# Sign pieces dealt out by the kind of item in the slot, and half of the first output projection moved ahead of the last eighth of the feed-forward

**Profile.** One profiled execution on the slowest core, in us unless ns is written; L12 is line 12 of the kernel. 1 busy time (PEld: TensorE's weight loads), 2 busy tenths in 40 slices (PEclk: granted clock), 3 DMA queues, 4 the chain that ended last, 5 costly groups with the idle time before them and its releaser, 6 DMA issues.

```text
span 5040.9 us, 63454 instructions; the slowest of 8 cores (5009.3 to 5040.9 us)
## 1 busy us (share of the span) xinstructions
PE 4653.6 (92%) x21076; PEld 2086.6 (41%) x21504; DVE 4208.0 (83%) x2437; ACT 3232.4 (64%) x3022; POOL 524.8 (10%) x889
## 2 busy tenths in 40 slices
PE   6989978899998899999999999999999999999999
PEld 3434433344443344444444444444444444444434
DVE  7876468788997899899899999999999999989800
ACT  5655578899996898699689456456446446533311
POOL 1111100000001000100100111110110010011111
PEclk9999989999999999999999999999999999999999
DMA  9877988888668767766866688543453453369976
GB/s 240 198 173 166 224 214 198 209 201 207 217 208 246 224 202 229 241 207 204 254 214 202 216 186 183 160 134 117 138 138 117 134 142 117 130 171 193 186 139 101
DMA packets 317056, 930.11 MB, mean 185 GB/s; under 512 B 47040, under 2 KB 112320, under 8 KB 307008
## 3 DMA queue, kind: packets, MB, share of 16 engines
q0 software_dynamic: 123200, 422.63, 37.6%
q1 hardware_dynamic: 193536, 503.38, 31.9%
HBM read 787.33 MB, written 251.27 MB: 206 GB/s over the span
## 4 chain that ended last, share of the span: by engine, by line
PE 60%; ACT 11%; DMA 11%; issue 9%; DVE 8%; SPq 0%; ACTq 0%; DVEq 0%; POOL 0%; POOLq 0%
PE PG L861 53%; PE PY L911 5%; DVE xb L1071 3%; DMA dnf<-early 3%; DMA guf<-early 3%; ACT early L1252 2%; DMA zsp<-stage 2%; ACT dA L1317 2%; DVE xb L1066 2%; ACT L1269 1%; ACT L1317 1%; ACT early L1296 1%; DMA big<-ygsp 1%; ACT early L1299 1%; ACT small L1269 1%
## 5 line engine op out<-in xcount | busy, mean ns | idle before, releaser
L861 PE MATMUL PG<-big,ring 128*128 128x512 bf16 x17749 | 4077.3, 385 | 202.2 <-ACT small L1269 47.0
L861 PEld LDWEIGHTS PG<-big,ring 128*128 128x128 fp8e4 (+1 forms) x18128 | 1783.7, 99 | 2389.5 <-issue 342.4
L1071 DVE TENSOR_TENSOR_SCAN xb<-dA,xb 128x2048 bf16<-128x2048 f32 x512 | 2263.1, 4420 | 204.2 <-ACT dA L1317 203.2
L1317 ACT ACTIVATE dA<-mid,a_sb 128x2048 f32<-128x2048 bf16 x512 | 1023.2, 2000 | 92.6 <-DVE xb L1071 87.6
L1080 DVE TENSOR_TENSOR xb<-xb,tab 128x2048 bf16<-128x2048 bf16 x512 | 624.0, 1219 | 0.1
L1283 ACT ACTIVATE stage<-PG 128x512 f32<-128x512 f32 (+1 forms) x160 | 108.7, 679 | 739.0 <-PE PG L861 604.9
L911 PE MATMUL PY<-xb,identb 128*128 128x512 bf16 x2010 | 514.8, 382 | 44.1 <-DVE xb L1080 41.6
L1269 ACT ACT_TABLE_LOAD x256 | 328.4, 1283 | 302.4 <-PE PG L861 297.0
L1252 ACT ACTIVATE early<-early 128x1024 fp8e4<-128x1024 f32 x384 | 395.4, 1045 | 186.8 <-DMA guf<-early 102.6
L1066 DVE TENSOR_TENSOR xb<-mid,tab 128x2048 bf16<-128x2048 bf16 x384 | 465.1, 1211 | 6.3 <-DVE mid L1050 6.1
L1317 ACT ACT_TABLE_LOAD x320 | 410.6, 1283 | 59.5 <-DVE xb L1071 54.4
(11 more groups left out here) (83 smaller groups left out, 1730.7 us busy)
## 6 DMA issues: line engine op xcount, KB each, us to landing
early<-wgu SPq DMA_DIRECT2D x256, 512.0 KB, 6.1
ring<-guf POOLq DMA_DIRECT2D x256, 512.0 KB, 5.3
ring<-win POOLq DMA_DIRECT2D x128, 512.0 KB, 8.6
early<-wd SPq DMA_DIRECT2D x128, 512.0 KB, 5.7
ring<-dnf POOLq DMA_DIRECT2D x128, 512.0 KB, 5.8
guf<-early SPq DMA_DIRECT2D x256, 128.0 KB, 6.2
mid<-xsp SPq DMA_DIRECT2D x64, 512.0 KB, 7.3
outT<-stage POOLq DMA_DIRECT2D x128, 256.0 KB, 6.2
```

Of the source, the lines that this page charges most:

```text
L861: mm = e.matmul(out, w[:, o + k * 128:o + (k + 1) * 128], rhs[k], start=(k == 0), stop=(k == len(rhs) - 1))
L1071: e.tensor_tensor_scan(xb[:, g % 4, :], dA[:, g % 2, :], xb[:, g % 4, :], 0.0, ALU.mult, ALU.add).then_inc(S["scan"], 1)
L1317: e.activation(dA[:, g % 2, :], delta[:, i % 2, :], AF.Exp, scale=a_sb[:, i % KDI, s:s + 1]).then_inc(S["exp"], 1)
```

**Starting point.**

| what | value |
|---|---|
| median of 3 runs | 5055.91 us |
| profiled execution, its own time | 5042.46 us |
| its span (slowest core) | 5040.9 us |
| PE, DVE, ACT busy, share of the span | 92%, 83%, 64% |
| first evictions of dn items of parts 0, 1, 2 | in 1540:1590, 1940:1990, 2390:2440 us |
| first and last silu of a gu item | at 1259.4 and 4379.2 us |
| sign activations in 1590:1640, 1890:1940, 2040:2090 us | 12, 8, 10 |
| load of a sign piece, issue to landing | 6.1 us (gate, up), 5.7 us (down) |
| store of a gate or up piece, issue to landing | 6.2 us |

**Computes.**

```python
xn = layernorm(x)                                   # x: (8, 2048, 2048)
# Mamba branch, 4096 channels, 16 states
xz = in_proj_w @ xn                                 # x half and z half
x  = silu(conv4(x)); dt, B, C = x_proj(x)
delta = softplus(dt_proj_w @ dt + b)
h_t = h_(t-1) * exp(delta_t * A) + delta_t * B_t * x_t   # per state, along 2048 tokens
y  = (sum over 16 states of h * C) + D * x
a  = out_proj_w @ (y * silu(z))
# ternary feed-forward, hidden size 8192
xq = round-to-int8(rms_norm(xn)) / s
p  = silu(xq @ sign(W_g).T) * (xq @ sign(W_u).T)
f  = p @ sign(W_d).T
out = x + a + f
```

**Change tried.** Two things. First, the rate at which sign pieces are handed to slots. Before, it follows the slot's number: about 0.95 a slot up to slot 63, 1.5 up to 96, 2 up to 111, then 1.4 until all 384 are done at about slot 248. After, it follows the kind of item in the slot before: 1.0 for z, 1.5 for gu and 2.3 for dn of the first part, 0.85 for gu and 2.7 for dn of the later parts, with all done by slot 252. Second, the 16 oa items of the first half of the tokens run between parts 6 and 7 of the feed-forward. Part 7 then reads its activations from buffer 1 and writes its products to buffers 2 and 0, and the loads of those buffers move accordingly.

```diff
-for k in range(8):
+for k in range(7):
     ITEMS += ffn(k)
-ITEMS += [("oa", p, m) for p in range(2) for m in range(16)] + [("ob", 0, m) for m in range(16)]
+ITEMS += [("oa", 0, m) for m in range(16)] + ffn(7) + [("oa", 1, m) for m in range(16)]
+ITEMS += [("ob", 0, m) for m in range(16)]
...
+def sign_schedule():
+
+    due, d, left = [], EARLY_SIGNS, 0
+    for g in range(SP):
+        kinds = [ITEMS[n] for n in at_slot(g - 1)] if g else []
+        kind, k = (kinds[0][0], kinds[0][1]) if kinds else ("none", 0)
+        left += {"z": 20, "gu": 30 if k == 0 else 17, "dn": 46 if k == 0 else 54, "none": 30}[kind]
+        d, left = min(N_SIGN, d + left // 20), left % 20
+        due.append(d)
+    return due
+
+
+SIGNS_DUE = sign_schedule()
+
+
 def signs_due(g):
-    if g < 0:
-        return EARLY_SIGNS
-    if g < 64:
-        d = EARLY_SIGNS + (g + 1) * 61 // 64
-    elif g < 97:
-        d = EARLY_SIGNS + 61 + (3 * (g - 63)) // 2
-    elif g < 112:
-        d = EARLY_SIGNS + 110 + 2 * (g - 96)
-    else:
-        d = 192 + (7 * (g - 111)) // 5
-    return min(N_SIGN, d)
+    return EARLY_SIGNS if g < 0 else SIGNS_DUE[g]
...
-Q_SLOT = 2
+def q_slot(k):
+    return 1 if k == 7 else 2
+
+
+def p_slots(k):
+    return (2, 0) if k == 7 else (0, 1)
...
-for k in range(1, 8):
+for k in range(1, 7):
     add_load(2, "q", k % 4, DONE[INDEX["gu", k - 1, 31]])
-add_load(2, "yg", 0, DONE[INDEX["gu", 7, 31]])
-add_load(0, "yg", 1, DONE[INDEX["dn", 7, 15]])
-add_load(1, "yg", 2, DONE[INDEX["dn", 7, 15]])
-add_load(2, "yg", 3, SUB_AT[INDEX["oa", 0, 15], 0])
+add_load(2, "yg", 0, DONE[INDEX["gu", 6, 31]])
+add_load(0, "yg", 1, DONE[INDEX["dn", 6, 15]])
+add_load(1, "q", 3, DONE[INDEX["dn", 6, 15]])
+add_load(1, "yg", 2, DONE[INDEX["gu", 7, 31]])
+add_load(2, "yg", 3, DONE[INDEX["dn", 7, 15]])
```

More of the change, by code:

```diff
@@ L215, in sign_place @@
     return "dn", (r - 128) // 4, h * 4096 + (r % 4) * 1024
-def signs_due(g):
-    if g < 0:
-        return EARLY_SIGNS
-    if g < 64:
-        d = EARLY_SIGNS + (g + 1) * 61 // 64
-    elif g < 97:
-        d = EARLY_SIGNS + 61 + (3 * (g - 63)) // 2
-    elif g < 112:
-        d = EARLY_SIGNS + 110 + 2 * (g - 96)
-    else:
-        d = 192 + (7 * (g - 111)) // 5
-    return min(N_SIGN, d)
+def sign_schedule():
[8 more added lines that the diff above has]
+SIGNS_DUE = sign_schedule()
+assert SIGNS_DUE[SP - 4] == N_SIGN
+def signs_due(g):
+    return EARLY_SIGNS if g < 0 else SIGNS_DUE[g]
 def sign_pieces(g):
@@ L328 @@
     NEEDS[INDEX[part[:3]], part[3]] = k
-for k in range(8):
+for k in range(7):
     NEEDS[INDEX["gu", k, 0], 0] = 4 + k
-for part, k in ((("oa", 0, 0, 0), 12), (("oa", 0, 0, 1), 13), (("oa", 1, 0, 0), 14), (("oa", 1, 0, 1), 15),
+for part, k in ((("oa", 0, 0, 0), 11), (("oa", 0, 0, 1), 12), (("gu", 7, 0, 0), 13), (("oa", 1, 0, 0), 14),
+                (("oa", 1, 0, 1), 15),
                 (("ob", 0, 0, 0), 16), (("ob", 0, 0, 1), 17), (("ob", 0, 0, 2), 18), (("ob", 0, 0, 3), 19)):
@@ L487, in p_unit @@
         def p_unit(k, u):
-            return x_slot(u // 16, u % 16)
+            return x_slot(p_slots(k)[u // 16], u % 16)
         def stage_of(e):
@@ L835, in moving @@
                 if kind == "gu":
-                    return [x_slot(Q_SLOT, k) for k in range(16)]
+                    return [x_slot(q_slot(a), k) for k in range(16)]
                 if kind == "dn":
```

**Effect.** The edit cost 2.1% of the run time.

The kernel after took 5157.71 and 5161.82 us where the kernel before took 5053.67 and 5055.91 us: ratio 1.0208, with a 95% interval of 1.0164 to 1.0252. That is about 105 us slower. Other executions of both, in which the cores of one die ran at a lower granted clock, are left out.

What follows compares the result with a forecast made beforehand. It took ScalarE as fullest in gate-and-up slots, VectorE and TensorE close behind, and piece transfers as limiting the down-projection slots. Terms -41 + 65 + 10 = +34 us gave 5090 us, between 5005 and 5150, with 0.87 for within 2%.

Steps and rivals of the forecast that it cites:

- the waits of the pieces lie on the path: Down-projection slots: ScalarE's waits on piece transfers hold back the next exponential, scan and state sums, so idle time isn't free.
- the price of the slots in parts 1 and 2: 34 down-projection slots at 2.7 pieces: 10.2 us where 8.1 to 8.5 us now, about 1.9 us more each, 65 us.
- The 3.4 us: Best pace per sign piece with two buffers taking turns: a conversion of 1.06 us, then a load of 5.7 us.
- the gain in the gate-and-up slots: Parts 1 to 3, 102 slots losing 0.55 pieces of 1.05 us each: 0.4 us gained a slot, 41 us.
- 10 us for part 0: 17 down-projection slots of the first part, at 2.3 pieces a slot: 10 us more.
- nothing for the moved projection: Moved oa items: same matmuls, both waits for the gated product, 19.3 us together, stay; tail unchanged; counted 0.

**Why the direction was right and the size was not.**

**The cause.** Giving 2.7 sign pieces to each slot with a down-projection item of the later parts, in place of 1.4, put more transfers into those slots than two buffers each way can turn round, and ScalarE waited for them in program order ahead of the next exponential. The 34 slots of down-projection items in parts 1 and 2 of the feed-forward went from 265.9 to 372.4 us, 106.5 us of a difference of 115.3 us between the profiled spans. In the first of the two stretches TensorE's matmuls for the items made 73.8% of the chain that ended last before, and 4.0% after, where the stores of the pieces made 50.1%. With the old dealing of the pieces and the moved output projection the kernel took 5041.5 us, where the kernel before took 5033.8 to 5050.8 us in the same job, and those slots 7.85 us each, as before. With the loads cut to an eighth the slots went from 10.95 to 8.97 us, and with a third store buffer as well to 8.11 and 8.78 us in the two stretches, all with the same conversions on ScalarE.

**Right: the waits of the pieces lie on the path.** The prediction held that ScalarE's idle 16 to 19 us in 50 of the down-projection slots can't be filled with pieces for nothing, as the pieces' transfers can't keep up and their waits pass on to exponential, scan and matmul. The trace after shows just that chain: 72.2 us of ScalarE's waits in 187 us, 65.5 us of VectorE's for the exponential. But it took the idle time for waits on transfers everywhere. That holds for part 0, with two pieces a slot: 47.6 us of such waits in 151 us. In parts 1 and 2 before, at 1.4 pieces, they were 5.9 us in 133 us, and 35.5 us were waits for TensorE. There ScalarE did have room for the conversions, as the run with small loads and a third store buffer shows (8.11 us a slot with the 42 conversions); what had no room was the stream of loads and stores.

**The step that failed: the price of the slots in parts 1 and 2, 65 us where 106.5 us were measured.** The prediction took 1.9 us more a slot, 10.2 us in place of 8.1 to 8.5 us. Measured were 10.95 us in place of 7.82 us, 3.1 us more. Both ends were off. The slots before were 7.8 us and not 8.3: the difference, about 0.5 us over 34 slots, is 16 of the 41.5 us missed. The other 25 us are the pace of the pieces. The prediction put it between 3.4 and 4.2 us and took about 3.8; measured is 4.2 us from one conversion to the next (42 of them from 2000.0 to 2171.1 us), the slow end of its range, with 2.5 to 2.6 conversions to a slot. The 3.4 us came from a round trip of a conversion of 1.06 us and a load of 5.7 us. What ended last was the store, issued 0.43 us after the load and landing 5.8 us later; the rows on which the prediction leaned name the store too, as `DMA dnf<-early`. So a buffer's turn is about 1.06 + 0.5 + 5.8 = 7.4 us, or 3.7 us a piece at best. The rest up to 4.2 us has no run of its own. The timeline shows what fits it, pieces that are ready but stand behind an exponential of 1.99 us, an eviction and four short activations of the softplus. TensorE was slower as well: in 1990 to 2170 us its granted clock is 0.91 where it was 0.98 in the same items before (1978 to 2108 us). After an idle stretch of 9.49 us a set of 32 matmuls took 9.31 us, with part of it at the lower of the two levels, 1.2 and 2.4 GHz; an earlier set in the same stretch took 7.07 us. With 4.0% of the chain on these matmuls, the clock can explain little of the loss.

**Missed: the gain in the gate-and-up slots, 17 us where 41 us were forecast.** ScalarE lost 0.44 pieces a slot there (33 in place of 48 in the 34 slots of part 1) and 14.7 us of work, but the slots of parts 1 to 3 won only 0.16 us each in place of 0.4. In part 1 the idle time of ScalarE in front of the softplus, which waits for a sum on VectorE, grew from 6.5 to 13.9 us, and TensorE's wait for the other softplus activation stayed at 8 us (8.4 before, 8.0 after). The engines hand work to each other in turn there, and making one of them lighter moves its idle time more than it shortens the turn. That reading rests on the two traces alone; no run tests it.

**Nearly right: 10 us for part 0, and nothing for the moved projection.** The down-projection slots of part 0 cost 14.6 us more. They took 150.6 us and 155.6 us in two executions with the old dealing of the pieces, so about 5 us of that can be scatter. The two waits for the gated product, 19.3 us before, are 20.2 us after, and the run with the move alone is within the runs of the kernel before.

**The sum.** -41 + 65 + 10 was forecast, +34 us; the two traces give -17 + 106.5 + 14.6 and 11 us in the other stages. Of these 11 us, 7 lie from the down-projection items of part 3 on, and are scatter between cores: the median of the eight cores is 1973.0 us before and 1971.8 us after there. Nearly all the others lie in the z items, where 69 conversions ran in place of 65; no run tests that part. Both large terms were off in the same direction, so 5157.7 us fell past the upper end of 5150 us.

**What to carry to other kernels.**

When work that comes with transfers is to fill an engine's idle time, ask two things: what the idle time is, and whether the transfers can keep up with the work. Here ScalarE was idle because it waited for TensorE, so the conversions themselves would have fitted, but the loads and stores of the pieces would not; the waits of 1 to 5 us on stores in the stage that already had two pieces a slot told the limit. Take the pace of a double-buffered stream from the last transfer of a turn, its issue and what stands in front of it on the engine, not from the landing of one transfer. Take the price of a slot as the difference to that slot's own time before. Then deal the pieces out evenly in time, or give the stream more buffers in both directions, before making any stretch of it denser.

**What the runs showed of the hardware.**

A transfer's time to landing depended strongly on what else was being moved: the same 128 KB store took 5.8 us behind a 512 KB load and 2.9 us behind a 64 KB load, with the DMA share of the stretch at 0.79 and 0.56. Whether the load just ahead on the same queue or the share did more is not shown, but 256 KB stores on GpSimd's queue, which has no such loads, went from 6.4 to 3.4 us in the same stretches.

Cutting a load from 512 to 64 KB took its median landing from 5.5 to 3.0 us, not to an eighth; the shortest of the small ones took 1.8 us. The Trainium skill, "DMA: Bandwidth & Descriptors", section "Anatomy of one DMA — SWDGE (gpsimd) path", has a fixed part of about 2.0 us, mostly the wait until the last byte is confirmed, beside a part that grows with the bytes. It states this for transfers issued from GpSimd; these were issued from SyncE, and their shortest, 1.8 us, is near that fixed part and a little under it.

The two transfers of a turn ended nearly together: with the store's wait taken away, a wait of 65.3 us for the load stood where 72.2 us of waits for the store had been. By the medians, 5.5 us for the load and 5.8 us for the store issued 0.43 us after it, the store landed an estimated 0.7 us later. A releaser in the profile names only the last of several conditions, and the next one can stand as close behind it.
